# Reformer attention on one core: rotations copied to SBUF, search counts on ScalarE, and a new order of a group's work

## The chip, the cores and the metric

The kernel runs on one core of one Trainium2 chip. The metric is the device time of one execution in microseconds, from a program that does everything in one launch. Three runs of the kernel before took 1902.82, 1910.98 and 1924.89 us, so the median is 1910.98. A separate profiled execution took 1902.62 us; its span, from the first to the last instruction, is 1900.8 us.

The core has TensorE (matmul, PE in the profile, its weight loads PEld), VectorE (DVE), ScalarE (ACT), GpSimd (POOL) and the DMA queues (SP and others). Every engine works through its own queue in the written order; semaphores order one engine's work against another's.

## The reference, cut to what matters

The model is a small language-model tower on 32 sequences of 256 tokens with width 128. Embedding and position are followed by two reversible layers (LSH attention and a feed-forward), a gated recurrence and a mixture of eight experts. The change concerns only the LSH attention of the second layer:

```
qk = (x @ Wqk) in 8 heads of 16;  v = (x @ Wv) likewise
rot = einsum('bhsd,hrdk->bhrsk', qk, rots)             # 4 hashes, 32 directions each
buckets = argmax(concatenate([rot, -rot], -1), -1)     # 64 buckets
order = argsort(buckets);  inv = argsort(order)        # stable
sqk, sv = gather by order, in chunks of CS = 64 tokens
k = sqk / (norm(sqk) + 1e-6)
kk, vv = each chunk beside the one before it
scores = einsum('bhrcwd,bhrcud->bhrcwu', sqk, kk) / sqrt(16)
out = softmax(scores) @ vv, put back by inv, mean over the 4 hashes, @ Wo
```

## The kernel before

**How the sort is avoided.** Nothing is gathered. For each sequence the kernel finds the chunk number (0 to 3) of every token in every hash, and then computes the scores of all token pairs, their exponentials, and weights that are nonzero only where two tokens lie in the same or in neighbouring chunks. The chunk number needs the bucket of each token and three thresholds: the buckets at ranks 64, 128 and 192.

**The tiling.** A *batch* is one sequence (256 tokens, two tiles of 128). A *group* is four batches (`GB = 4`), so there are eight groups; 4 batches x 8 heads x 4 hashes are 128 rows, which is why the search is made for a whole group at once. `run` (L533) writes groups 0 to 5 as a loop of two groups and groups 6 and 7 after it. Each engine has a function `step(g, u, b, more, front)` that writes its part of batch `b` of group `g`; `more` means that there is a group after this one, `front` that there is one after that.

**The front of a group** (`front_in` L975, `project` L737, `take_qv` L984, `squares` L562, `take_qk` L1002, `guards` L567, `turn_qk` L761): ScalarE normalizes the inputs, TensorE transposes and projects them, ScalarE puts queries and values in their places and takes the square root of the norms, VectorE scales the keys, TensorE turns queries and keys so that the head's width lies on the partitions, and ScalarE copies both from PSUM.

**The hash pass** of a batch (`rotate` L769, `extremes` L580, `mark` L594, `turn_hits` L778, `take_hits` L1016, `index` L789, `take_keys` L1022): TensorE multiplies with the random directions into the four upper PSUM banks; VectorE reduces them twice (largest and smallest of 32), picks the winner and marks where it stands, all three big ones read from PSUM; the marks are turned on TensorE, copied by ScalarE, and another matmul makes of them the bucket numbers (`keys`). As VectorE reads PSUM until the marks are made, the next score matmuls, which need the same four banks, wait for `mark`.

**The search** (L601): for each of six bits VectorE compares the 256 bucket numbers with three candidates, each compare with a sum, and corrects the thresholds (L616 to L625). After the bits a tail (L628 to L641) makes the chunk numbers with running sums. `one_hots` (L644) makes them one-hot.

**The batch itself**: `scores` (L806) in two halves, each followed by a ScalarE exponential (`exps` L1011); `turn_c`, `take_c`, `windows`, `take_windows` for the chunks; `sums` (L824), `window_sum`, `denominators`, `invert`, `spread_r`, `back`, `spread` (this one writes `wm`, L670), which give each token's weight; then `fill` (L848) puts the weights for two heads at a time into PSUM, `weigh` (L653) multiplies the exponentials with them, `attend` (L861) and `output` (L870) finish, and `residual` (L672) adds to `x1` and takes statistics.

**The order.** In batches 0 to 2 the chain of the next batch's weights runs beside the hash pass of batch `b + 1` of the next group. Between the groups (batch 3) there stand, on VectorE, the whole search with the front's pieces put between its bits, then the one-hots and hash pass 0 of the group after. `start_group` (L932) is TensorE's part of it. The first scores of a batch are computed one step ahead.

## Time and profile before

| | |
|---|---|
| profiled execution | 1902.62 us |
| its span | 1900.8 us |
| runs | 1902.82, 1910.98, 1924.89 us |
| mean granted TensorE clock | 0.778 |
| busy, share of span | PE 66%, PEld 48%, DVE 61%, ACT 36%, POOL 18% |
| attention, from its first instruction to its last | about 198.7 to 1118 us |

The page gives busy time by engine and by group of instructions. The timeline lists instructions in order of time: start, duration, engine, line, operation, what it writes and reads, how often, and in brackets how long the engine was idle before and which engine's instruction released it. A line with x4 or x16 merges that many. Idle time of an engine that doesn't set the end costs nothing. The granted clock is a share of full speed: 1.00 is the higher of TensorE's two levels (2.4 GHz), 0.5 the lower.

### The profile page before, as it was taken

How to read it: one execution, taken by the hardware profiler on the slowest of the kernel's cores; microseconds unless marked ns; L12 is line 12 of the kernel's file. 1: busy time of each engine (PE TensorE's matmuls, PEld its weight loads, DVE VectorE, ACT ScalarE, POOL GpSimd, SP SyncE). 2: the span in 40 equal slices, each digit the busy share in tenths (PEclk: the TensorE clock that was granted, in tenths of full speed). 3: DMA queues.
4: the chain of work that ended last, by engine and by line, in shares of the span. 5: the costliest groups of instructions: out<-in, count | busy, mean ns of one | idle time of the engine just before them, and what ended most of it. 6: DMA issues, size and time to landing. Idle time of an engine off the chain costs nothing. (4 is left out here: it accounts for less than half of the span.)

```text
span 1900.8 us, 29626 instructions
## 1 busy us (share of the span) xinstructions
PE 1263.9 (66%) x10289; PEld 919.1 (48%) x10289; DVE 1161.1 (61%) x2623; ACT 693.0 (36%) x1071; POOL 345.3 (18%) x380
## 2 busy tenths in 40 slices
PE   4489356858687786858684779966581238687850
PEld 2257344636455554636453436733280126576750
DVE  1343566778777776777778445369947588433324
ACT  2244243445435353445542324433320036333320
POOL 6640000000000000000000047022200000377760
PEclk9789756979878786879887879987755555699995
DMA  3210000000000000000000000040031000433329
GB/s 67 36 21 1 6 0 1 2 1 2 1 2 1 1 2 2 1 1 2 1 1 1 1 12 0 0 180 0 0 89 11 0 0 0 62 78 77 76 45 265
DMA packets 61038, 49.81 MB, mean 26 GB/s; under 512 B 15872, under 2 KB 54784, under 8 KB 59904
## 3 DMA queue, kind: packets, MB, share of 16 engines
q1 hardware_dynamic: 45440, 28.77, 5.1%
q0 software_dynamic: 7168, 15.35, 4.9%
q10 hardware_dynamic: 8320, 4.19, 0.7%
q8 instruction: 73, 1.20, 0.3%
q14 instruction: 37, 0.30, 0.1%
HBM read 25.75 MB, written 22.54 MB: 25 GB/s over the span
## 5 line engine op out<-in xcount | busy, mean ns | idle before, releaser
L657 DVE TENSOR_TENSOR at_ee<-ps,at_ee 128x1024 f32<-128x1024 f32 x128 | 150.9, 1220 | 65.1 <-PE ps L856 62.9
L1115 POOL CAST at_cp<-at_cn 128x128 f32<-128x128 bf16 x64 | 16.8, 296 | 930.0 <-DVE at_cn L650 733.6
L1013 ACT ACTIVATE at_ee<-ps 128x2048 f32<-128x2048 f32 x64 | 120.1, 1877 | 72.8 <-PE ps L809 72.4
L433 ACT ACTIVATE f_ht<-ps,b1c 128x512 f32<-128x512 f32 x128 | 88.0, 687 | 122.1 <-PE ps L387 122.1
L387 PE MATMUL ps<-f_lt,f_w 128*128 128x512 f32 x256 | 126.7, 641 | 7.5 <-ACT f_lt L427 7.5
L1739 POOL DMA_INDIRECT ex_xg<-expert_rows,gather_i x80 | 77.6, 970 | 292.9 <-POOLq L1667 268.8
L856 PE MATMUL ps<-at_wm,at_ctm 32*128 32x256 f32 x1024 | 109.1, 434 | 29.6 <-DVE at_wm L670 18.5
L396 PE MATMUL ps<-f_w,f_ht 128*128 128x128 f32 x1024 | 118.9, 275 | 0.0
L1868 ACT ACTIVATE ex_ht<-ps,ex_bs 128x256 f32<-128x256 f32 x160 | 66.3, 471 | 141.3 <-PE ps L1823 110.8
L396 PEld LDWEIGHTS ps<-f_w,f_ht 128*128 128x128 f32 x1024 | 116.9, 192 | 1.9 <-issue 1.9
L809 PE MATMUL ps<-at_qf,at_kf 32*128 32x256 f32 x1024 | 87.4, 461 | 41.1 <-ACT at_ee L1013 26.1
L584 DVE TENSOR_REDUCE at_hi<-ps 128x64 f32<-128x2048 f32 x32 | 73.3, 2292 | 42.3 <-PE ps L773 42.3
L856 PEld LDWEIGHTS ps<-at_wm,at_ctm 32*128 32x128 f32 x1024 | 71.1, 203 | 57.8 <-DVE at_ee L657 27.5
L830 PE MATMUL ps<-at_ee,at_cp 128*32 128x256 f32 x1024 | 91.0, 516 | 5.2 <-ACT at_mt L1037 5.2
L1654 PE MATMUL ps<-ro_pay,ro_oh_lo 128*128 (+1 forms) x512 | 66.7, 194 | 30.8 <-DVE ro_oh_lo L1627 29.4
L1748 POOL DMA_INDIRECT expert_out<-ex_yw,ex_scat x80 | 79.1, 988 | 34.6 <-issue 20.1
L809 PEld LDWEIGHTS ps<-at_qf,at_kf 32*128 32x128 f32 x1024 | 59.8, 221 | 51.5 <-ACT at_ee L1013 29.1
L1018 ACT ACTIVATE at_hits_t<-ps 128x2048 bf16<-128x2048 bf16 x32 | 60.1, 1877 | 64.8 <-PE ps L785 64.8
L1836 PE MATMUL ps<-ex_we,ex_ht 128*128 128x128 f32 x640 | 81.7, 283 | 0.0
L387 PEld LDWEIGHTS ps<-f_lt,f_w 128*128 128x128 f32 x256 | 50.2, 207 | 62.4 <-issue 52.4
L1823 PE MATMUL ps<-ex_xt,ex_we 128*128 128x256 f32 x320 | 79.0, 391 | 1.0 <-DVE ex_xt L1759 1.0
L1836 PEld LDWEIGHTS ps<-ex_we,ex_ht 128*128 128x128 f32 x640 | 77.9, 199 | 0.2
(253 smaller groups left out, 2666.4 us busy)
## 6 DMA issues: line engine op xcount, KB each, us to landing
expert_out<-re_zero SPq DMA_DIRECT2D x8, 1024.0 KB, 10.7
fin_y<-expert_out SPq DMA_DIRECT2D x16, 512.0 KB, 6.2
expert_rows<-ro_xh SPq DMA_DIRECT2D x16, 256.0 KB, 2.3
ex_we<-in_ew_dram SPq DMA_DIRECT2D x16, 256.0 KB, 4.0
out_dram<-x ACTq DMA_DIRECT2D x8, 512.0 KB, 5.8
ex_xg<-expert_rows,gather_i POOLq DMA_INDIRECT x80, 3.6
expert_out<-ex_yw,ex_scat POOLq DMA_INDIRECT x80, 2.3
x<-in_emb_dram,ids POOLq DMA_INDIRECT x64, 3.3
```

Of the source, the lines that this page charges most:

```text
L387: nc.tensor.matmul(ps[:, H0 + c, :], w1[:, c * P:(c + 1) * P], lt[:, u, :], start=True, stop=True).then_inc(s_h, 1)
L396: ins = nc.tensor.matmul(ps[:, Y0 + u, t * P:(t + 1) * P], ht[:, u, c, t * P:(t + 1) * P], w2[:, c, :], start=(c == 0), stop=(c == FC - 1))
L433: nc.scalar.activation(ht[:, u, c, :], ps[:, H0 + c, :], ACT.Gelu_apprx_tanh, bias=b1c[:, layer, c:c + 1]).then_inc(s_ht, 1)
L657: nc.vector.tensor_tensor(e2, ps[:, j:j + 2, :].rearrange("p b w -> p (b w)"), e2, ALU.mult)\
L809: ins = nc.tensor.matmul(ps[:, 4 + j, e * S:(e + 1) * S], kf[32 * j:32 * j + 32, v, e, b * S + t * P:b * S + (t + 1) * P], qf[32 * j:32 * ...
L830: ins = nc.tensor.matmul(d_ps[32 * j:32 * j + 32, :], cp[:, b % 2, t, h, :], ee[:, b % 2, t, h, :], start=(i == 0), stop=(i == 3))
L856: ins = nc.tensor.matmul(ps[:, j, e * S:(e + 1) * S], ctm[32 * j:32 * j + 32, e, t * P:(t + 1) * P], wm[32 * j:32 * j + 32, :], start=True ...
L1013: nc.scalar.activation(ee[:, b % 2, t, :, :].rearrange("p h w -> p (h w)"), ps[:, 4:8, :].rearrange("p b w -> p (b w)"), ACT.Exp).then_inc ...
L1739: nc.gpsimd.indirect_dma_start(out=xg[:, n % NBUF, t, :], out_offset=None, in_=rows_dram, in_offset=bass.IndirectOffsetOnAxis(ap=gather_i[ ...
L1748: nc.gpsimd.indirect_dma_start(out=y_dram, in_=yw[:, m % NBUF, t, :], in_offset=None, out_offset=bass.IndirectOffsetOnAxis(ap=scat[:, m % ...
L1823: ins = nc.tensor.matmul(ps[:, 2 + 2 * (j % 2) + c // 2, c % 2 * S:(c % 2 + 1) * S], we1[:, e % 2, c * P:(c + 1) * P], xt[:, j % 2, :], st ...
L1836: ins = nc.tensor.matmul(ps[:, 6 + j % 2, t * P:(t + 1) * P], ht[:, j % 2, c, t * P:(t + 1) * P], we2[:, u, c, :], start=(c == 0), stop=(c ...
```

## The change

All engines' `step` functions and the code around them are rewritten; what is computed stays the same.

- The rotations are copied from PSUM to an SBUF tile `rsb` by ScalarE (`take_rot`); VectorE's three big operations of a hash pass read that. There is one `rsb`, so a copy waits for the marks of the pass before. `mark` and `turn_hits` come in two halves.
- The search's three counts a bit are made by ScalarE as sums of signs (`counts`); VectorE's `update` corrects the thresholds. The order on ScalarE puts other work between the counts.
- Keys are scaled in place of the queries once these are turned (`scale_keys`), so `k_tm` and its memset go.
- The front of the group after next is written in the third batch up to `take_qv`, and the rest into the turnover. Hash passes 0 and 1 of a group lie in the turnover, 2 and 3 in batches 0 and 1; the third batch has none.
- Both halves of a batch's scores are written in the step before it for batches 1 and 2; `window_sum`, `invert` and `spread` stand between the pieces of a hash pass.

```diff
-                lt = psb("lt", [P, TG * P])
-                k_tm = psb("k_tm", [P, TG * H, 32])
+                rsb = psb("rsb", [P, 2 * XR, NK])
+                lt = rsb[:].rearrange("p y k -> p (y k)")[:, 0:TG * P]
+                hits = psb("hits", [P, 2 * XR, NK], BF16)
...
 # VectorE
+                        def scale_keys(g):
+                            dve.wait_ge(s_qkt, g * 2 + 1)
...
+                        def highest(g, p):
+                            dve.wait_ge(s_rsb, g * GB + p + 1)
+                            nc.vector.tensor_reduce(hi[:], rsb[:], AX.X, ALU.max)
...
+                        def mark(g, p, half, first=False):
+                            m = g * GB + p
+                            if not first:
+                                dve.wait_ge(s_ht, m * 2 - 1 + half)
...
+                        def update(g, i):
+                            bit, got = NBUCKET >> (i + 1), counts_[i % 2]
+                            dve.wait_ge(s_cnt, g * 6 + i + 1)
+                            link(nc.vector.tensor_tensor(ok, got, C("signs"), ALU.is_ge))
+                            link(nc.vector.scalar_tensor_tensor(out=low, in0=ok, scalar=float(-bit), in1=low,
                                                                 op0=ALU.mult, op1=ALU.add))
+                            if bit > 1:
+                                nc.vector.tensor_scalar(cand, low, float(-(bit // 2)), None, ALU.add).then_inc(s_cand, 1)
+                            link(nc.vector.scalar_tensor_tensor(out=gone, in0=got, scalar=float(-S), in1=ok,
+                                                                op0=ALU.add, op1=ALU.mult))
+                            nc.vector.tensor_tensor(less, less, gone, ALU.min)
...
+                            elif b < 2 and more:
+                                p = b + 2
+                                highest(g + 1, p)
+                                lowest(g + 1, p)
                                 window_sum(n + 1)
+                                extreme(g + 1, p)
+                                invert(n + 1)
+                                mark(g + 1, p, 0)
+                                spread(n + 1)
+                                residual(n)
+                                mark(g + 1, p, 1)
+                                statistics(n)
...
+                        def turnover(g, v, n, ahead, done=None):
+                            weigh_done(0)
+                            begin(g)
+                                squares(ahead)
+                            weigh_done(1)
+                                guard_queries(ahead)
+                            update(g, 0)
+                            weigh_done(2)
+                            update(g, 1)
+                            weigh_done(3)
+                            update(g, 2)
+                                scale_keys(ahead)
+                            update(g, 3)
+                                residual(done)
+                                statistics(done)
+                                highest(ahead, 0)
+                            update(g, 4)
+                                lowest(ahead, 0)
+                            update(g, 5)
+                                extreme(ahead, 0)
+                                mark(ahead, 0, 0)
+                                mark(ahead, 0, 1)
+                            tail(g)
+                                highest(ahead, 1)
+                            one_hots(g, v)
+                                lowest(ahead, 1)
+                            window_sum(n)
+                                extreme(ahead, 1)
+                            invert(n)
+                                mark(ahead, 1, 0)
+                            spread(n)
+                                mark(ahead, 1, 1)
...
 # TensorE, step
+                            if more:
+                                pe.wait_ge(s_keys, (g + 1) * GB + b + 1)
                             fill(n, 0)
                             fill(n, 1)
+                            fill(n, 2)
...
+                            if b < 2:
+                                scores(n + 1, u, b + 1, 0)
+                            else:
+                                scores(n + 1, u, b + 1, 1)
                             fill(n, 3)
+                            turn_c(n + 1, u, b + 1)
+                                turn_hits(g + 1, p, 0)
+                            if b < 2:
+                                pe.wait_ge(s_exp, (n + 1) * 2 + 1)
+                                scores(n + 1, u, b + 1, 1)
+                            windows(n + 1)
+                            if b == 2 and front:
+                                turn_in(g + 2)
+                                turn_hits(g + 1, p, 1)
+                            sums(n + 1, b + 1)
+                            attend(n, u, b)
+                            denominators(n + 1)
+                            output(n)
+                            back(n + 1)
+                                index(g + 1, p)
+                            if b == 0 and more:
+                                rotate(g + 1, v, 3)
+                            if b == 1:
+                                scores(n + 2, u, 3, 0)
+                            if b == 2 and front:
+                                project(g + 2)
 # TensorE, turnover
+                                turn_queries(ahead)
+                                rotate(ahead, u, 0)
+                                pe.wait_ge(s_rsb, ahead * GB + 1)
+                            scores(n, v, 0, 0)
+                                attend(done, u, 3)
+                            scores(n, v, 0, 1)
+                                output(done)
+                                turn_keys(ahead)
+                                rotate(ahead, u, 1)
+                                turn_hits(ahead, 0, 0)
+                                turn_hits(ahead, 0, 1)
+                                index(ahead, 0)
                             turn_chunks(g)
                             turn_c(n, v, 0)
                             windows(n)
                             sums(n, 0)
                             denominators(n)
+                                rotate(ahead, u, 2)
                             back(n)
...
 # ScalarE
+                        def take_rot(g, p, first=False):
+                            m = g * GB + p
+                            act.wait_ge(s_rot, m + 1)
+                            if not first:
+                                act.wait_ge(s_hit, m * 2)
+                            nc.scalar.activation(rsb[:].rearrange("p y k -> p (y k)"), whole, ACT.Identity).then_inc(s_rsb, 1)
...
+                        def counts(g, i):
+                            act.wait_ge(s_cand, g * 6 + i + 1)
+                            got = thr[:, (2, 6)[i % 2], :]
+                            for k in range(3):
+                                ins = nc.scalar.activation(flags[:, k, :], rows, ACT.Sign, bias=thr[:, 1, k:k + 1],
+                                                           accum_out=got[:, k:k + 1])
+                            ins.then_inc(s_cnt, 1)
...
 # ScalarE, step: exps(.., 0), take_c, exps(.., 1) for b < 2; exps(.., 1), take_c for b == 2
+                            take_windows(n + 1)
+                            if b == 2 and front:
+                                take_lt(g + 2)
+                                take_hits(g + 1, p)
+                            take_o(n)
+                            spread_r(n + 1)
+                                take_keys(g + 1, p)
+                            if b == 0 and more:
+                                take_rot(g + 1, 3)
+                            if b == 1:
+                                exps(n + 2, 3, 0)
+                                    front_in(g + 2)
+                            if b == 2 and front:
+                                take_qv(g + 2, u, late=True)
 # ScalarE, turnover
+                            counts(g, 0)
+                                roots(ahead)
+                                take_turned(ahead, 0, qf[:, u, :, :])
+                            counts(g, 1)
+                                take_rot(ahead, 0)
+                            counts(g, 2)
+                            exps(n, 0, 0)
+                                take_o(done)
+                                    spread_v(v_late, u, 1)
+                            counts(g, 3)
+                            exps(n, 0, 1)
+                            counts(g, 4)
+                                take_turned(ahead, 1, kf[:, u, :, :])
+                            counts(g, 5)
+                                take_rot(ahead, 1)
+                                take_hits(ahead, 0)
+                                take_keys(ahead, 0)
+                            take_c(n, first=(done is None))
+                            take_windows(n)
+                            spread_r(n)
+                                take_rot(ahead, 2)
```

Before the first group, TensorE and ScalarE write the four hash passes of group 0 first, then the front of group 1, and then the last `take_hits(0, 3)` and `take_keys(0, 3)`; before the change those two came ahead of the front of group 1.

## Rows read from the trace of the kernel before

**Rows 1.** The page: busy us, share of the span and instructions of each engine.

```profile
PE 1263.9 (66%) x10289; PEld 919.1 (48%) x10289; DVE 1161.1 (61%) x2623; ACT 693.0 (36%) x1071; POOL 345.3 (18%) x380
```

**Rows 2.** Windows: stretch, length, busy of PE, PEld, DVE, ACT, POOL, clock, DMA.

```profile
448.22:464.92 16.70, 14.71 (x206) 10.52 (x204) 14.15 (x16) 8.51 (x10) 0.00 (x0) 1.00 0.01 2
...
482.20:534.71 52.51, 29.88 (x273) 21.79 (x275) 37.87 (x114) 22.99 (x33) 1.58 (x6) 0.77 0.01 2
...
1014.69:1055.20 40.51, 15.40 (x175) 9.33 (x179) 27.45 (x103) 8.52 (x10) 1.54 (x6) 0.71 0.00 1
```

**Rows 3.** Timeline of VectorE: `wm`, written at the end of a batch's chain.

```profile
428.82 0.43 DVE L670 TENSOR_TENSOR at_wm<-ps,at_mt 128x256 f32<-128x256 f32 x1 [2.72 <-PE ps L844]
...
480.54 0.42 DVE L670 TENSOR_TENSOR at_wm<-ps,at_mt 128x256 f32<-128x256 f32 x1 [0.16 <-PE ps L844]
...
531.36 0.42 DVE L670 TENSOR_TENSOR at_wm<-ps,at_mt 128x256 f32<-128x256 f32 x1 [2.79 <-PE ps L844]
...
589.06 0.42 DVE L670 TENSOR_TENSOR at_wm<-ps,at_mt 128x256 f32<-128x256 f32 x1
...
1053.54 0.42 DVE L670 TENSOR_TENSOR at_wm<-ps,at_mt 128x256 f32<-128x256 f32 x1 [1.25 <-PE ps L844]
...
1069.28 0.43 DVE L670 TENSOR_TENSOR at_wm<-ps,at_mt 128x256 f32<-128x256 f32 x1 [0.77 <-PE ps L844]
```

**Rows 4.** Timeline of all engines in and behind a batch.

```profile
455.29 1.93 PE L830 MATMUL ps<-at_ee,at_cp 128*32 128x256 f32 x32
...
465.82 1.88 ACT L1013 ACTIVATE at_ee<-ps 128x2048 f32<-128x2048 f32 x1 [1.38 <-PE ps L809]
...
469.07 0.84 ACT L1032 ACTIVATE at_ctm<-ps,const 128x256 f32<-128x256 bf16 x2 [1.37 <-PE ps L817]
...
477.84 0.63 PE L837 MATMUL ps<-const,at_ws 128*128 128x32 f32 x4
...
479.84 0.66 PE L844 MATMUL ps<-const,at_rx 128*128 128x128 f32 x4
...
481.02 1.16 PE L856 MATMUL ps<-at_wm,at_ctm 32*128 32x256 f32 x16 [0.52 <-DVE at_wm L670]
...
482.20 2.36 DVE L657 TENSOR_TENSOR at_ee<-ps,at_ee 128x1024 f32<-128x1024 f32 x2 [1.23 <-PE ps L856]
```

**Rows 5.** Groups of VectorE's instructions: names, shapes, count, busy, mean ns, idle.

```profile
L584 DVE TENSOR_REDUCE at_hi<-ps 128x64 f32<-128x2048 f32 x27 | 61.9, 2292 | 25.5 <-PE ps L773 25.5
...
L564 DVE TENSOR_REDUCE at_nrm<-at_xh 128x64 f32<-128x1024 f32 x6 | 7.3, 1220 | 13.2 <-ACT at_xh L992 13.2
```

**Rows 6.** Timeline of ScalarE in the turnover.

```profile
483.93 3.18 ACT L979 ACTIVATE at_xh<-x,at_nmr,rstd 128x128 f32 x8
...
500.01 1.28 ACT L1004 ACT_TABLE_LOAD   x1
```

**Rows 7.** Timeline of TensorE in the turnover.

```profile
494.59 3.72 PE L747 MATMUL ps<-at_wqv,at_lt 128*128 128x256 f32 x16 [0.43 <-ACT at_lt L987]
...
510.34 2.81 PE L756 MATMUL ps<-const,at_k_tm 128*128 128x128 f32 x16 [2.06 <-ACT at_qf L1007]
...
516.02 0.40 PE L803 MATMUL ps<-at_identb,at_chunk 128*128 128x128 bf16 x2 [2.87 <-DVE at_chunk L641]
...
520.87 3.64 PE L830 MATMUL ps<-at_ee,at_cp 128*32 128x256 f32 x32 [0.47 <-ACT at_mt L1037]
...
533.07 1.16 PE L856 MATMUL ps<-at_wm,at_ctm 32*128 32x256 f32 x16 [1.75 <-issue]
```

**Rows 8.** Timeline of VectorE: two counts, and the tail's first instruction.

```profile
489.39 0.48 DVE L618 TENSOR_SCALAR_CACHE_REDUCE at_flags<-at_rows,at_thr 128x256 bf16<-128x256 bf16 x1
...
489.79 0.08 DVE L618 DVE_READ_ACCUMULATOR at_flags<-at_rows,at_thr 128x1 f32 x1
...
508.88 0.16 DVE L628 TENSOR_TENSOR at_thr<-const,at_thr 128x3 f32<-128x3 f32 x1
```

**Rows 9.** Timeline of VectorE: the first search begins.

```profile
270.71 0.29 DVE L605 TENSOR_SCALAR at_kbits<-at_keys 128x256 int32<-128x256 int32 x1 [5.79 <-ACT at_keys L1024]
```

459 lines of the change are left out of this document (221 added, 238 removed).

## The prediction

> **What bounds the kernel now.** I read the page's engine totals first [rows 1]: no engine is busy for more than 66% of the span, so no total decides and the stage has to be read by itself. The change touches only `attention()`. The windows view cuts pieces out of that stage [rows 2]: in a batch that carries a hash pass VectorE is busy for 14.2 of 16.7 us, TensorE for 14.7, ScalarE for 8.5. In the stretch between two groups, which I call the turnover, VectorE is busy for 37.9 of 52.5 us, TensorE for 29.9, ScalarE for 23.0. So VectorE leads, with short gaps, but a chain of hand-overs lies right beside it: the turnover without a next group's front still takes 40.5 us with 27.5 busy on VectorE, and in the last group, which has no hash pass, the first batch takes 15.7 us from one `wm` (the end of a batch's chain) to the next [rows 3]. That row warns: taking work off VectorE can win about 1 us in a batch, since scores, exp, sums, denominators, inverse, spread and back follow one another whatever VectorE does.
>
> From `wm` at 428.82 to 480.54 three batches take 51.7 us, the turnover to 531.36 another 50.8; the next three batches take 57.7 [rows 3]. I work at the quick one: 102.5 a group, or 102.8 from fill to fill (16.7, 16.7, 17.3 and 52.05, the last from 481.02 to 533.07 [rows 4, 7], with some 1.2 at the loop's turn that only "issue" accounts for).
>
> **The new step, batches 0 and 1.** I follow the written order with the durations of rows 4; zero is the first fill matmul. Fill to first weigh takes 1.2 (481.02 to 482.20), a weigh 1.2. Fill 2 waits for weigh 0 (2.4). Both halves of the scores now sit in this step: scores 0 starts at 3.05 and takes 1.15, as 16 fill matmuls of the same shape do; its exp runs from 4.25 to 6.15 (1.88); then ScalarE takes the chunks (two pieces in 0.84 and a third, 1.1 in all: 7.4), and only then comes the exp of the other half, to 9.3. Sums wait for it: to 11.2 (1.93); attend, as many matmuls, to 13.1; from the denominators' start to `wm` 2.7 (477.84 to 480.54), with back 2.0 behind that start: 15.1. The fill used to come 0.5 after `wm`, so at 16.3. But the change puts `index` (1.15) and `rotate` or the next scores (1.0 to 1.15) on TensorE behind back (0.55) and ahead of the next fill: 15.1 + 0.55 + 1.15 + 1.0 = **17.8**. VectorE could weigh at 18.0 and gets its fill at 19.0, so TensorE's queue decides. Before: 16.7. Cost: **+1.1** in each of two batches.
>
> **The third batch** has no hash pass: VectorE is 7.4 us lighter (three scans of 2048 elements at 2.29 [rows 5] and small ones), and this gain isn't cashed. `front_in` (3.2 [rows 6]) stands ahead of the second exp on ScalarE and moves it to 5.2 to 7.1; chunks to 8.25, windows to 9.05; TensorE turns the inputs (1.0) and half the hits ahead of the sums, 10.05; attend 11.9, denominators 13.8, back 15.5 to 16.0; `index` 1.15; then `project`, 16 passes that took 3.7 with a wait in them [rows 7], stands ahead of the turnover's fills: 16.0 + 1.15 + 3.55 = **20.7** against 17.3 before: **+3.4**. Nothing covers it: it is in TensorE's own queue, and the turnover's weighs wait behind it.
>
> **The turnover**, zero at its first fill. What goes: 18 counts on VectorE, 0.40 from start to start [rows 8], 7.2 us. What comes: six hand-overs to ScalarE. The trace has no Sign with a sum. Bounds for three: below 3 x 0.40 = 1.2 (the spacing of `front_in`'s pieces, 3.18 for 8 [rows 6]); above 2.0, three of 0.49 with a sum's read of 0.17 each (the longer term from the same row without overlap, the read twice the 0.08 of VectorE [rows 8]). I take 1.5: the pieces overlap, but each has a read behind it.
> The Trainium skill (ScalarE: Activation LUTs, What ACT_TABLE_LOAD costs) gives 280 ns plus 0.833 ns an element with a pointer bias and 93 ns of overlap; by that, as an estimate, 256 elements are spaced 0.40, the lower end, and the sum would be 0.3 x 6 a group less.
>
> Now along ScalarE's and VectorE's queues: weigh 0 to 2.4, `rows` 3.4, counts 0 to 4.95, table load 1.28 [rows 6] and root to 6.55, guard 6.9; turned queries 2.8 (the second turn's, after a pause like this one [rows 7]) 9.5; `take_turned` 1.88 to 11.35, counts 1 to 12.9, rotate meanwhile to 13.4 at the lower clock, the copy of the rotations to 15.3, counts 2 to 16.8, table load and exp to 20.0, `ot` and the late values 1.1, counts 3 to 22.5, exp to 24.4, counts 4 to 25.9; turned keys from 24.5 to 26.8, taken by 28.7, counts 5 to 30.2, update 31.0, extreme and two half marks to 34.0, tail 7.3 (508.88 to 516.02, and one more small one [rows 8, 7]) 41.3. `highest` of the next pass stands ahead of the one-hots: 43.6, although the turned chunks are there at 41.8; one-hots, chunks and windows 3.5 (47.1); sums 3.64 as at 520.87, since TensorE had idled [rows 7], 50.75; from there to `wm` 2.7, with 0.35 for `rotate` (1.17) ahead of back, and 0.5: next fill at **54.3**, against 52.05. Cost **+2.3**. VectorE idles some 15 us of it, as before 14.6: only elsewhere, behind counts 1, 2 and 3 and behind the sums.
>
> A rule that speaks for the copies to SBUF: VectorE: DVE Perf Modes, Rules for kernel authors (the Trainium skill), says to copy a matmul's output out of PSUM if many operations read it. The same page has reductions at one element a cycle from either memory; with that the trace agrees, 1024 from SBUF 1.22 us, 2048 from PSUM 2.29 [rows 5]. By the first VectorE would win, by the rows it wins nothing; I give it 0.
>
> **A group:** 1.1 + 1.1 + 3.4 + 2.3 = 7.9, for groups 0 to 5 **+47**.
>
> **The rest.** Before the first group the last keys come out behind the whole front of group 1 instead of ahead of it. From the last mark to the search: `lt` 1.5, `project` cold 5, squares, queries and values 3.1, hits 2, `index` cold 1.9, keys 0.6, about 14 against 5.8 now [rows 9]. The search and what follows take about as long as now, when they hold a wait for the squares instead: **+8** (3 to 12; a memset fewer and the passes a little closer are in the lower end). Group 6: two batches +1.1, the third -1.3 (no front), its turnover 38 against 40.5: **-2**. Group 7, batches 0 and 1 with both scores inside: 17 to 22 against 15.7: **+6** (3 to 12). Other stages: nothing in them changes, 0. POOL's and SP's queues: nothing is moved past them.
>
> Sum 47 + 8 - 2 + 6 = **+59**. The profiled execution took 1902.6 us, so **1962 us**. That execution is at the low end of the three timed runs (1902.8, 1911.0, 1924.9), so a median may lie some 8 above the sum; the range has room for it.
>
> **Rivals.** (A) *VectorE stays the bound and only gets lighter.* Its busy time falls by 7.2 in each of eight turnovers, its gaps stay: 1902.6 - 58 = 1845. For it: its gaps in a batch are 2.5 us. Against: the last group's 15.7 without its work. Chance 0.13. (B) *A wash.* A second hash pass in the turnover fills the waits: VectorE's busy time there is 37.9 - 7.2 + 7.4 = 38.1, and if its 14.6 of idling shrink by the 5.6 that the batches lose, the time is 1900 to 1920. It decides where three counts (1.5) are shorter than the VectorE work written between them (1.2 to 2.5). Chance 0.15. (C) *Sign needs its own table.* Rows 6 have the load for the root; there is one more at the next exp, and none at Identity or Square. Were Sign in neither table, five more loads of 1.28 would fall in each of eight turnovers: +51, 2013. The Trainium skill (ScalarE: Activation LUTs, Table sets: the hidden batching unit) says that cheap functions are filler in every set; by that there is no further load. Chance 0.04. (D) *The lower clock meets a chain that now runs over TensorE.* Sums took 3.64 against 1.93 [rows 7, 4], and attend and scores would stretch likewise: 5 us a batch, where VectorE used to hide part (57.7 for three against 51.7 [rows 3]). 3 us more in two batches of each group: +36, 1998. Chance 0.10. My forecast: 0.58.
>
> Within 1% (1892 to 1930; the three runs, 1.2% apart, tell no less from no change) lies B. So faster 0.13, same 0.15, slower 0.72. Range 1905 to 2010: it takes in D, the upper cost of the counts (0.5 x 6 x 7 = 21) and most of B, and leaves out A and C.
>
> **What would show it.** Right: 17 to 18.5 in batches 0 and 1, 20 to 22 for the third, 53 to 56 of turnover; VectorE's idle time before the updates put down to ScalarE; TensorE's first fill waiting for its own queue alone. Wrong: a group under 103, a third batch under 17, or a turnover under 47, which would need the counts to run beside VectorE's work.

## The result and the profile after

Four runs of the changed kernel took 1975.29 to 1980.76 us, median 1980.35; four of the kernel before, beside them, had the median 1913.44. The ratio is 1.0342 (95% interval 1.0279 to 1.0406): slower. The profiled execution took 1980.72 us, with a span of 1978.9. That is 78.1 us more than the 1900.8 of before, where the prediction's sum had 59, and it is taken apart by `wm` (the end of a batch's chain) below.

The page's busy times:

```profile
PE 1276.0 (64%) x10289; PEld 918.9 (46%) x10289; DVE 1092.8 (55%) x2381; ACT 817.6 (41%) x1427; POOL 346.3 (17%) x380
```

Against [rows 1] VectorE is 68 us lighter, ScalarE 125 heavier, TensorE 12 heavier with the same number of matmuls: its mean granted clock was 0.765 where it was 0.778. So the change did what it says, and the time went the other way from VectorE's load.

Windows of the kernel after, from `wm` to `wm` (length, busy of PE, PEld, DVE, ACT, POOL, granted clock, DMA). The first two are a batch 0 and the batch 1 behind it, then batch 2, a turnover, and a batch 0 after the loop's turn:

```profile
680.42:702.12 21.70, 18.67 (x160) 12.39 (x161) 13.42 (x15) 9.54 (x11) 0.54 (x2) 0.61 0.00 1
...
702.12:719.74 17.62, 13.76 (x202) 10.01 (x201) 14.01 (x17) 10.13 (x12) 0.00 (x0) 1.00 0.01 2
719.74:737.32 17.58, 13.49 (x178) 10.12 (x178) 8.49 (x12) 12.75 (x21) 0.00 (x0) 1.00 0.00 1
737.32:796.32 59.00, 34.51 (x325) 23.02 (x324) 36.34 (x89) 31.94 (x64) 1.55 (x6) 0.74 0.00 1
796.32:818.22 21.90, 14.67 (x160) 10.53 (x161) 13.29 (x14) 9.54 (x11) 0.58 (x2) 0.77 0.01 3
```

Read the clock column beside the length. Batches 1 and 2 have the full clock and 17.6 us; batch 0 has fewer matmuls (160 against 202), a clock of 0.61, TensorE busy for 18.7 of 21.7 us, and is 4 longer. One of the quickest batches 0 of the kernel before had a clock of 0.89:

```profile
428.82:446.48 17.66, 16.10 (x201) 11.79 (x201) 14.18 (x16) 8.16 (x11) 0.53 (x2) 0.89 0.01 2
```

In batch 2 VectorE is busy for 8.5 of 17.6 us: its relief bought nothing. The turnover is 59.0 against about 52 before, with 1.5 us less work on VectorE than in [rows 2] and 9 more on ScalarE.

All 32 `wm` of both traces give this table (us, sums over the stretches):

| | before | after | difference | forecast |
|---|---|---|---|---|
| start to first `wm` | 321.2 | 332.3 | +11.0 | +8 |
| groups 0 to 5 | 640.2 | 696.2 | +56.0 | +47 |
| group 6 | 92.2 | 96.0 | +3.9 | -2 |
| group 7 | 48.1 | 55.0 | +6.9 | +6 |

The rest of the program gives the other 0.3 of the 78.1. Within the groups the batches 0 take 20.1 to 21.9 (before 17.7 to 21.4), batches 1 take 17.6 each (16.7, in two groups 19.1 to 19.3), batches 2 take 17.6 to 19.2 (17.4 to 19.0), and turnovers 58.8 to 59.3 (50.8 to 53.5).

The prediction counted from fill to fill. The timeline of TensorE has those fills:

```profile
680.95 2.21 PE L922 MATMUL ps<-at_wm,at_ctm 32*128 32x256 f32 x16 [0.56 <-issue]
...
704.09 1.15 PE L922 MATMUL ps<-at_wm,at_ctm 32*128 32x256 f32 x16
...
721.69 1.15 PE L922 MATMUL ps<-at_wm,at_ctm 32*128 32x256 f32 x16
...
738.30 3.72 PE L811 MATMUL ps<-at_wqv,at_rsb 128*128 128x256 f32 x16
741.95 1.16 PE L922 MATMUL ps<-at_wm,at_ctm 32*128 32x256 f32 x16
...
858.31 1.16 PE L922 MATMUL ps<-at_wm,at_ctm 32*128 32x256 f32 x16
...
913.05 2.21 PE L922 MATMUL ps<-at_wm,at_ctm 32*128 32x256 f32 x16 [0.56 <-issue]
```

Batch 0 took 23.1 (704.09 - 680.95), batch 1 17.6, batch 2 20.3 with the 3.7 of `project` right ahead of the last fill, and a turnover without the loop's turn 54.7 (858.31 to 913.05). In batch 0 a fill of 16 matmuls takes 2.21 in place of 1.15.

One group isn't all of them: batch 0 took 20.5 to 23.2, and the two turnovers that end in the loop's turn 57.7 and 57.8. The means over groups 0 to 5, from fill to fill, with the cost that the forecast gave each:

| | before | after | forecast for after | difference | forecast |
|---|---|---|---|---|---|
| batch 0 | 19.1 | 22.0 | 17.8 | +2.9 | +1.1 |
| batch 1 | 17.5 | 17.6 | 17.8 | +0.1 | +1.1 |
| batch 2 | 17.9 | 20.6 | 20.7 | +2.7 | +3.4 |
| turnover | 52.2 | 55.8 | 54.3 | +3.6 | +2.3 |
| a group | 106.7 | 116.0 | 110.6 | +9.3 | +7.9 |

Inside the turnover (timeline of all engines):

```profile
751.95 1.88 ACT L1109 ACTIVATE at_qf<-ps 128x2048 f32<-128x2048 f32 x1 [3.72 <-PE ps L820]
753.73 0.50 ACT L1122 ACTIVATE at_flags<-at_rows,at_thr 128x256 bf16<-128x256 bf16 x1
...
755.20 1.88 ACT L1116 ACTIVATE at_rsb<-ps 128x2048 f32<-128x2048 f32 x1
755.33 0.16 DVE L627 TENSOR_TENSOR at_thr<-at_thr,const 128x3 f32<-128x3 f32 x1 [4.08 <-ACT at_flags L1122]
...
757.13 2.09 PE L874 MATMUL ps<-at_qf,at_kf 32*128 32x256 f32 x16 [2.08 <-ACT at_rsb L1116]
759.15 3.59 PE L932 MATMUL ps<-at_ee,at_vp 128*32 128x256 f32 x32
...
765.31 0.16 DVE L627 TENSOR_TENSOR at_thr<-at_thr,const 128x3 f32<-128x3 f32 x1 [4.72 <-ACT at_flags L1122]
...
786.96 0.39 PE L882 MATMUL ps<-at_identb,at_cn 128*128 128x128 bf16 x2 [2.92 <-DVE at_cn L663]
...
789.51 3.64 PE L895 MATMUL ps<-at_ee,at_cp 128*32 128x256 f32 x32 [0.47 <-ACT at_mt L1152]
...
799.75 2.21 PE L922 MATMUL ps<-at_wm,at_ctm 32*128 32x256 f32 x16 [3.46 <-issue]
```

The second update on VectorE waits 4.08 us and the profile names the counts. But ScalarE itself stood idle for 3.72 just before, for the turned queries, and only then came the copy of the queries and the counts: the three counts take 1.5 us, what they stand behind is longer. Matmuls for scores, attend and sums run at 2.09, 3.59 and 3.64, at full clock 1.15, 1.9 and 1.93.

Groups of instructions (busy us, mean ns, idle before and its releasers):

```profile
L1122 ACT ACTIVATE at_flags<-at_rows,at_thr 128x256 bf16<-128x256 bf16 x144 | 71.1, 497 | 8.3 <-DVE at_rows L620 6.4 <-DVE at_thr L631 1.9
...
L1122 ACT ACTIVATION_READ_ACCUMULATOR at_flags<-at_rows,at_thr 128x1 f32 x144 | 27.3, 190 | 0.0
...
L1116 ACT ACTIVATE at_rsb<-ps 128x2048 f32<-128x2048 f32 x32 | 60.1, 1877 | 65.2 <-DVE at_hits L607 57.9 <-PE ps L839 7.3
...
L627 DVE TENSOR_TENSOR at_thr<-at_thr,const 128x3 f32<-128x3 f32 x48 | 7.7, 161 | 85.6 <-ACT at_flags L1122 84.4
...
L676 DVE TENSOR_TENSOR at_ws<-ps,at_mt 128x256 f32<-128x256 f32 x32 | 13.6, 424 | 115.8 <-PE ps L895 115.8
...
L586 DVE TENSOR_REDUCE at_hi<-at_rsb 128x64 f32<-128x2048 f32 x32 | 72.8, 2276 | 16.4 <-ACT at_rsb L1116 16.4
...
L1128 ACT ACT_TABLE_LOAD x7 | 9.0, 1283 | 0.1
...
L1105 ACT ACT_TABLE_LOAD x6 | 7.7, 1283 | 0.1
```

VectorE now waits 84 us where the counts come last and 116 for the sums. Its scan from SBUF takes 2276 ns, from PSUM it took 2292 [rows 5]: nothing gained, as forecast. A sign sum takes 0.50 and its read 0.19, and counts start 0.49 apart, so three take 1.48, against 1.5 taken. The Trainium skill (ScalarE: Activation LUTs, What ACT_TABLE_LOAD costs) gave 0.40 for the spacing, an estimate from its figures; the measured 0.49 decides. Loads stand only at the exp and the root, none at a Sign, so rival C is out; by the Trainium skill (ScalarE: Activation LUTs, Table sets: the hidden batching unit) cheap functions are filler in every set, and the trace agrees.

Ahead of the first group (timeline of VectorE), the search starts at 280.37 where it was 270.71 [rows 9], 9.7 later:

```profile
280.37 0.29 DVE L616 TENSOR_SCALAR at_kbits<-at_keys 128x256 int32<-128x256 int32 x1 [13.68 <-ACT at_keys L1139]
```

### The profile page after: what moved, and what is told of

Its sections match the earlier page's. It is cut to its first block and busy times, and to the rows that moved or that the text cites. A ratio compares the mean times of both kernels' runs of the same rounds, so it can differ in the third digit from the quotient of the medians.

```text
span 1978.9 us, 30001 instructions
## 1 busy us (share of the span) xinstructions
PE 1276.0 (64%) x10289; PEld 918.9 (46%) x10289; DVE 1092.8 (55%) x2381; ACT 817.6 (41%) x1427; POOL 346.3 (17%) x380
## 5 line engine op out<-in xcount | busy, mean ns | idle before, releaser
L922 PE MATMUL ps<-at_wm,at_ctm 32*128 32x256 f32 x1024 | 132.8, 466 | 62.1 <-DVE at_ee L670 50.6
L922 PEld LDWEIGHTS ps<-at_wm,at_ctm 32*128 32x128 f32 x1024 | 88.7, 223 | 90.3 <-DVE at_ee L670 68.8
L874 PE MATMUL ps<-at_qf,at_kf 32*128 32x256 f32 x1024 | 107.5, 495 | 26.0 <-ACT at_rsb L1116 14.4
L895 PE MATMUL ps<-at_ee,at_cp 128*32 128x256 f32 x1024 | 85.3, 491 | 23.4 <-ACT at_ee L1128 16.1
L874 PEld LDWEIGHTS ps<-at_qf,at_kf 32*128 32x128 f32 x1024 | 68.6, 234 | 40.4 <-ACT at_ee L1128 16.1
L1116 ACT ACTIVATE at_rsb<-ps 128x2048 f32<-128x2048 f32 x32 | 60.1, 1877 | 65.2 <-DVE at_hits L607 57.9
L586 DVE TENSOR_REDUCE at_hi<-at_rsb 128x64 f32<-128x2048 f32 x32 | 72.8, 2276 | 16.4 <-ACT at_rsb L1116 16.4
```

What stands on the lines that cost most here:

```text
L874: ins = nc.tensor.matmul(ps[:, 4 + j, e * S:(e + 1) * S], kf[32 * j:32 * j + 32, v, e, b * S + t * P:b * S + (t + 1) * P], qf[32 * j:32 * ...
L895: ins = nc.tensor.matmul(d_ps[32 * j:32 * j + 32, :], cp[:, b % 2, t, h, :], ee[:, b % 2, t, h, :], start=(i == 0), stop=(i == 3))
L922: ins = nc.tensor.matmul(ps[:, j, e * S:(e + 1) * S], ctm[32 * j:32 * j + 32, e, t * P:(t + 1) * P], wm[32 * j:32 * j + 32, :], start=True ...
```

## The experiments

Each ratio is against runs of the kernel before on the same chip; that of the kernel after is 1.0342. Differences under some 0.5% can't be told from nothing in the medians, so there the traces, of one execution each, carry the reading.

**1. `index` ahead of `back`.** Batches 0 to 2 of the kernel after:

```diff
-                            back(n + 1)
                             if more:
                                 index(g + 1, p)
+                            back(n + 1)
```

> The changed kernel with one edit: in batches 0 to 2 TensorE does index ahead of back instead of behind it. In the changed kernel's trace output ends about 0.5 us before back starts, so back would start some 0.6 later and the next fill, which now stands behind one operation instead of two, some 0.7 earlier. Theory (the next fill waits for TensorE's own queue): 0.7 in each of 21 batches, about -15 us, 1965. Rival (VectorE or ScalarE sets these batches, the queue behind back is slack): 0, 1980, or +10 because back is later.

Measured: 1979.57, ratio 1.0393 (1.036 to 1.0426), span 1975.7. In groups 0 to 5 the batches went 22.1, 17.25, 18.5 and the turnover 58.2, with the totals of after (116.0). This shift won nothing: 0.4 less in batch 1 and 0.8 less in the turnover came back as 0.7 more in batch 0 and 0.5 in batch 2.

**2. `project` behind the first two fills of the turnover.**

```diff
                             fill(n, 0)
                             fill(n, 1)
+                            if b == 3 and front:
+                                project(g + 2)
                             fill(n, 2)
```

> The changed kernel with one edit: project of the group after next stands behind the turnover's first two fills instead of ahead of them. Theory as in the prediction (project ahead of the fills costs its 3.7 us): -3.5 in each of six groups, -21 us, 1959. Rival (the turnover's chain runs through project itself: squares, root, turned queries, so weighing earlier wins nothing): 0 to +6 us, 1980 to 1986, with the root as late after the project as now.

Measured: 1998.18, ratio 1.0472 (1.044 to 1.0504). The weighs came earlier, and yet five of six turnovers took 62.7 to 62.9 in place of 59.0 (the sixth 61.6). TensorE's timeline shows why:

```profile
755.57 3.67 PE L820 MATMUL ps<-const,at_q_tm 128*128 128x128 f32 x16 [1.78 <-DVE at_q_tm L570]
```

The turned queries now wait for VectorE and stand 12.6 behind the last `wm` (742.94), against 11.2 in the kernel after (748.54 - 737.32); there they had no wait. `project` heads the chain squares, root, scaled queries, turned queries, and that chain, not the weighs, is what the turnover goes by. The later start accounts for 1.1 of the 3.5 in the mean; behind it the turned keys take 1.2 longer and the first rotations 0.9, at the lower clock (2.09 us for rotations that take 1.17 at the full one).

**3. `project` issued twice.**

```diff
-                                for t in range(4):
+                                for t in [0, 1, 2, 3] * 2:
```

> The kernel after with the 16 passes of `project` issued twice, 3.5 us more on TensorE at the end of the third batch of six groups, and twice before the first group. Theory (the prediction's: nothing covers `project`): +3.5 x 6 and 3 to 7 ahead of the first group, 24 to 28 over after, about 2006. Rival (the exp of the next block or ScalarE's takes cover it): under 8 over after. Second rival (it also keeps TensorE's clock up through the start of the turnover and gives back a part): +10 to +18.

Measured: 2008.42, ratio 1.051 (1.0483 to 1.0537), 28 over after. The six turnovers took 62.2 to 62.8, in the mean 3.6 more, and the first `wm` came 3.3 later. This is the "nothing covers it" of the prediction, in full: a microsecond put there is a microsecond of the kernel.

**4. Counts back on VectorE**, kernel after, `nc.scalar.activation(..., ACT.Sign, ...)` out and

```diff
+                            for k in range(3):
+                                ins = nc.vector.tensor_scalar(flags[:, k, :], rows, cand[:, k:k + 1], None, ALU.is_lt,
+                                                              ALU.add, accum_out=got[:, k:k + 1])
```

> The changed kernel with the counts back on VectorE, each three right before its update, in the same order otherwise. VectorE then has 7.2 us more in a turnover and ScalarE 9.4 less. Theory (ScalarE's queue is the turnover's chain, but VectorE lies close beside it: 30.8 us of work before the tail, which now starts at 34.4): -1.5 to -3 in each of eight turnovers, 1956 to 1968. Rival 1 (the hand-overs alone are what the change loses): VectorE uses the 10 us that it idles behind counts, -8 each, about 1920. Rival 2 (the counts on ScalarE are covered): VectorE gets the bound, +3 to +7 each, 2005 to 2035.

Measured: 1975.37, ratio 1.0359 (1.032 to 1.0397). No difference in the whole, but its parts differ. Turnovers took 59.6 to 62.3, in the mean 2.0 more than in the kernel after: up to the second exp they ran ahead of it, and then the last two updates' counts, 2.4 us, stood in VectorE's full queue ahead of the marks, and from the window sum to `wm` it took 1.0 more. Batches 0 took 1.8 less, batches 2 0.7 more, a group 0.9 more. And the first `wm` came at 326.1 instead of 332.3: the first search, which has the same front beside it, took 24.0 us up to its tail instead of 32.0. So the counts on ScalarE win some 1 us in a group and lose 6 ahead of the first; that the two balance is chance.

**5. One count instead of three.**

```diff
-                            for k in range(3):
+                            for k in range(1):
```

> The kernel after with one of the three sign sums of each update left out twice over (only the first threshold is counted, so the search finds wrong borders; the rest of the work is as it was): 0.98 us less on ScalarE for each of 48 updates. Theory (each update's counts are on the path, as the prediction's sum has them): 6 x 0.98 = 5.9 a turnover, 8 turnovers, 40 to 47 under after, about 1935. Rival (only the last two or three updates, and those of the search before the first group, are on the path): 15 to 25 under after. Second rival (counts are covered by VectorE's part of the turnover, as the run with the counts back on VectorE suggests): under 8.

This kernel leaves out two of the three sums and so finds wrong thresholds; the work around them is the same. Measured: 1973.99, ratio 1.0328 (1.0303 to 1.0352): 6 below after at most, where the prediction's sum would have 41 (0.98 x 6 x 7). Its groups:

```profile
L1123 ACT ACTIVATE at_flags<-at_rows,at_thr 128x256 bf16<-128x256 bf16 x48 | 24.0, 501 | 9.3 <-DVE at_rows L620 6.4 <-DVE at_thr L631 2.9
...
L627 DVE TENSOR_TENSOR at_thr<-at_thr,const 128x3 f32<-128x3 f32 x48 | 7.7, 161 | 82.8 <-ACT at_flags L1123 81.2
```

Two thirds of the counts are gone, and of the 84.4 us that VectorE waits "for counts" 81.2 are left. The row names the last releaser, but what is waited for stands ahead of it in ScalarE's queue: turned queries, a copy, an exp. In the turnovers with a front (58.7 to 60.3, in the mean 0.5 more) 1.0 of the 5.9 us shows: the first exp starts 0.6 sooner behind the scores before it, the second 0.5 sooner behind the first, while fills, rotations, turned keys and scans hide the rest. The window sum comes 0.6 sooner, and from there to `wm` it takes 4.2 in the mean in place of 3.0, as in four of the six turnovers the matmuls there run at the lower clock; run 7 shows such rows. Only group 6's turnover, which has no front, became shorter (37.1 against 40.6): there most of the counts are on the path.

**6. Each copy of the rotations made twice**, the second behind the first.

```diff
-                            nc.scalar.activation(rsb[:]..., whole, ACT.Identity).then_inc(s_rsb, 1)
+                            nc.scalar.activation(rsb[:]..., whole, ACT.Identity).then_inc(s_dup, 1)
+                            act.wait_ge(s_dup, m + 1)
+                            nc.scalar.activation(rsb[:]..., whole, ACT.Identity).then_inc(s_rsb, 1)
```

> The kernel after, with each copy of the rotations to SBUF made twice by ScalarE, the second behind the first: 1.97 us more for each of 32 copies. Prediction's working (copy 0 stands in ScalarE's queue of the turnover ahead of the second update's counts, copies 2 and 3 release the first half of the scores, copy 1 lies beside the search's tail): +1.9 and about +1.2 a group, so 20 to 28 us over the kernel after, near 2003. Rival (copies hidden everywhere): within 5 of after. Second rival (each copy on the path): +63, about 2043.

Measured: 2032.71, ratio 1.0625 (1.0601 to 1.0649), 52 over after, twice what I expected. In the means over groups 0 to 5, by `wm`: turnovers +3.5, batch 1 +3.7, batch 2 +0.6, batch 0 -0.5. The group of the score matmuls, and two rows of TensorE, the turned keys in a turnover and the first half of the scores in a batch 1:

```profile
L874 PE MATMUL ps<-at_qf,at_kf 32*128 32x256 f32 x1024 | 115.7, 553 | 38.5 <-ACT at_rsb L1118 32.4 <-ACT at_ee L1130 6.1
...
803.17 3.48 PE L820 MATMUL ps<-const,at_q_tm 128*128 128x128 f32 x16 [2.29 <-ACT at_ee L1130]
...
861.31 2.09 PE L874 MATMUL ps<-at_qf,at_kf 32*128 32x256 f32 x16 [0.67 <-ACT at_rsb L1118]
```

Scores wait 32.4 us for the copy, 14.4 in the kernel after, since they need the banks that it empties. Copy 0 costs about what I had said: the turned keys come 20.8 behind the turned queries in place of 18.6. But they take 3.48 where they took 1.97 in the kernel after, and everything up to the one-hots is then 3.6 later. In batch 1 the scores start 4.2 behind the first fill in place of 2.9, near the 1.2 that I had said; they take 2.09 at the lower clock in place of 1.15, and the batch ends 3.7 later. So the waits were priced rightly and the clock behind them wasn't: it doubled the bill. A copy that was meant to free PSUM early stands on the path itself at two of its four places. What the change would cost without the copies wasn't tried: VectorE would then hold the banks until the marks are made and another order is needed; nor was the copy tried alone in the kernel before.

**7. `one_hots` ahead of `highest`.**

```diff
-                            if ahead is not None:
-                                highest(ahead, 1)
                             one_hots(g, v)
                             if ahead is not None:
+                                highest(ahead, 1)
                                 lowest(ahead, 1)
```

> The kernel after with `one_hots` ahead of `highest` of the second hash pass on VectorE in the turnover. Theory (the prediction's: the scan of 2.3 in front delays the one-hots by 1.8, and chunks, windows and sums follow them): the turnover 1.5 to 1.8 shorter in seven groups, 10 to 14 under after, about 1967. Rival (the scans then stand in front of the window sums instead, and give the same time back): within 4 of after.

Measured: 1979.15, ratio 1.0365 (1.0313 to 1.0417): nothing. The prediction had this wait at 1.8 us a turnover, and the trace of after shows it (786.96, idle for 2.92 until the one-hots came). Turnovers stayed at 58.9 to 59.5. That is the rival's time, but not its cause. The sums start 50.3 to 51.0 behind the turnover's `wm` in place of 52.0 to 52.6, in the mean 1.6 sooner, and so does the window sum: the wait is gone, and the scans don't stand in front of the window sum. The time is lost between the window sum and the next `wm`, 4.75 in place of 3.03. TensorE in the kernel after, and then in this run, at the same place:

```profile
793.77 0.63 PE L902 MATMUL ps<-const,at_ws 128*128 128x32 f32 x4 [0.62 <-DVE at_ws L676]
794.33 1.17 PE L839 MATMUL ps<-at_rots,at_qf 16*128 16x128 f32 x32
795.58 0.71 PE L909 MATMUL ps<-const,at_ws 128*128 128x128 f32 x4
```
```profile
793.58 1.06 PE L901 MATMUL ps<-const,at_ws 128*128 128x32 f32 x4 [0.62 <-DVE at_ws L676]
794.57 2.09 PE L838 MATMUL ps<-at_rots,at_qf 16*128 16x128 f32 x32
796.60 1.22 PE L908 MATMUL ps<-const,at_ws 128*128 128x128 f32 x4
```

The same 40 matmuls run at the full clock there and at the lower one here. In the kernel after the clock had risen by the time that they came; with everything 1.6 sooner it hadn't. So the wait was on the path, and the clock took back what its end gave.

**8. Counts on ScalarE alone**, in the kernel before. Sign sums as in the change, in ScalarE's queue so:

```diff
+                                    counts(g + 1, 1)
                                     exps(n + 1, 0, 0)
+                                    counts(g + 1, 2)
                                     exps(n + 1, 0, 1)
                                 take_o(n)
                                 take_qv(g + 2, u)
+                                    counts(g + 1, 3)
+                                    counts(g + 1, 4)
                                 take_qk(g + 2, u)
+                                    counts(g + 1, 5)
```

> The kernel before with one part of the change alone: the counts of the search as sign sums on ScalarE (three in 1.57 instead of 1.2 on VectorE), put between the exps and the takes of ScalarE's queue where the search reaches them; three of the borders' links kept. Theory (nothing covers the search in the kernel before, so each of 48 updates pays 0.4 for the counts and 0.2 for the two hand-overs): +20 to +35, about 1940. Rival (VectorE waits for TensorE's front in the last two updates anyway, so only the first ones pay): +5 to +15. Second rival (the lighter VectorE wins): faster than before.

Measured: 2041.83, ratio 1.0698 (1.0636 to 1.0759), 134 us slower. All three expectations missed: the turnover took 70.3 to 70.9, 19 more. VectorE's timeline at the last update:

```profile
813.75 0.16 DVE L619 TENSOR_TENSOR at_thr<-at_thr,const 128x3 f32<-128x3 f32 x1 [9.79 <-ACT at_flags L1028]
```

The last counts stand behind two copies of turned queries and keys, each of which waits for TensorE. In the kernel before VectorE waits for the front for 2.1 us within the search; with the counts in one queue with the front, the search inherits its waits. The size belongs to the order that I chose; another might be cheaper, and wasn't tried. That a count waits for what stands ahead of it in ScalarE's queue is what run 5 shows too.

**9. Dummy matmuls in TensorE's waits, kernel after.** 53 bf16 matmuls of 256 columns in each turnover:

```diff
+                        def warm(bank, times):
+                            for _ in range(times):
+                                nc.tensor.matmul(ps[:, bank, 0:S], identb[:], wkey[:]..., start=True, stop=True)
```

> The changed kernel with added matmuls whose results nobody reads, in TensorE's waits of the turnover from the second rotate to the sums (16, 10, 6, 14, 5 and 2 of 128x256 bf16, 53 in all, a few us). Nothing else is changed. Theory (the first batch of a group takes 21.7 instead of 17.6 us and the sums 3.64 instead of 1.93 because TensorE had idled and runs at the lower clock): sums -1.7, first batch -4, seven times: -38 us, 1942. Rival (the slow first batch comes from the wait at the loop's turn or from something in its order): 0, 1980. Rival 2 (the added work delays what stands behind it): +1 to +2 a turnover, 1990.

Measured: 1962.07, ratio 1.0287 (1.0245 to 1.0329), clock 0.804 against 0.765. Windows of two batches 0:

```profile
440.53:462.27 21.74, 18.72 (x160) 12.42 (x161) 13.42 (x14) 9.54 (x11) 0.54 (x2) 0.61 0.00 1
672.21:691.05 18.84, 14.66 (x160) 10.51 (x161) 13.42 (x15) 9.55 (x11) 0.54 (x2) 0.82 0.00 1
```

Same work, and VectorE and ScalarE busy for as long; 0.61 or 0.82 makes 2.9 us. Of the first seven batches 0 four took 18.8 to 18.9 and three 21.7 to 22.0, hence half of what I expected. Two of those three stand behind the loop's turn, where TensorE waits 3.4 and 3.7 us with "issue" and where the kernel after had a clock of 0.76 and 0.77 already.

**10. The same in the kernel before.**

> The kernel before, with small dummy bf16 matmuls (256 columns each) put into the waits of TensorE between two groups, so that its clock does not fall there. Theory (the lower clock costs the kernel before about 5 us a group: its first batches of 17.7 to 21.4 and the sums at the lower clock go back to 16.7 and 1.9): about 30 to 35 us under before, 1870 to 1880, and the granted clock of the first batches at 0.9 or more. Rival (VectorE hides it in the kernel before): 1900 to 1912, no difference. Second rival (the dummies stand in front of matmuls that are waited for): slower than before by 10 or more.

Measured: 1893.86, ratio 0.9903 (0.987 to 0.9936): faster than both kernels, by half of what I expected. Windows of a batch 0:

```profile
637.35:654.19 16.84, 14.61 (x201) 10.44 (x201) 14.17 (x17) 9.46 (x12) 0.53 (x2) 1.00 0.00 1
```

With the clock at 1.00 batch 0 takes 16.84 in four of seven groups, where the kernel before had 17.7 at best (0.89); the two behind the loop's turn still take 20.0. Turnovers take 48.6 to 48.9 in four groups, where the quick ones of before take 50.8. On the other side batch 1 takes 19.1 to 19.3 in five groups instead of two.

**11. More of them in the kernel before**, 54 for 24 and 26 for 12.

> The kernel before with more dummy matmuls than in the first such run: 54 instead of 24 ahead of the turned queries and 26 instead of 12 ahead of the turned chunks, so that the wait of 4.0 and that of 2.4 are nearly filled. Theory (sums, rotations and turned queries of the turnover return to full clock, 3.64 to 1.93 for the sums alone): about 2 a turnover more than the first such run won, 1875 to 1882. Rival (the rows of the turnover with clock 0.7 to 0.8 stay where they are, as the fall comes from the later waits): 1890 to 1897. Second rival (the dummies now delay what is waited for): slower than 1897.

Measured: 1894.9, ratio 0.9917 (0.9889 to 0.9944): the first rival, no further gain. Windows around the one-hots and the sums, and TensorE's row of the sums:

```profile
516.50:520.00 3.50, 0.83 (x7) 0.52 (x7) 2.98 (x12) 0.00 (x0) 0.00 (x0) 1.00 0.00 0
520.00:528.00 8.00, 7.28 (x74) 3.93 (x74) 5.69 (x7) 1.49 (x4) 1.56 (x6) 0.57 0.01 2
```
```profile
522.87 3.64 PE L836 MATMUL ps<-at_ee,at_cp 128*32 128x256 f32 x32 [0.47 <-ACT at_mt L1048]
```

From 500 to 510 TensorE was now busy for 9.3 us of 10, at 1.00. Then it is busy for 0.83 of 3.5 us, still at 1.00, and the low clock comes after, in the busy stretch that follows: the sums still take 3.64. Here matmuls before a wait didn't help those behind it.

**12. Three edits together**, kernel after: counts on VectorE, dummies, `one_hots` first.

> The kernel after with three of the earlier edits at once: the counts back on VectorE, the dummy matmuls in the waits of the turnover, `one_hots` ahead of `highest`. Alone they gave -5, -18 and 0 against after. Theory (a chain over all engines whose parts are bound in turn, so edits add at most): 1955 to 1962, and still above the kernel before. Rival (with the clock up, the chain that is left runs over ScalarE, and the counts' 0.4 an update and the hand-overs come off in full): 1935 to 1945. Second rival (VectorE becomes the bound of the turnover and the dummies stand in its way): above 1970.

Measured: 1947.56, ratio 1.02 (1.0114 to 1.0285). Alone, against after, the three gave -5, -18 and -1; together -33. Turnovers took 56.2 to 56.8, and now the end of the wait of run 7 is kept: the sums run at the full clock, and so does what follows them.

```profile
761.30 1.93 PE L904 MATMUL ps<-at_ee,at_cp 128*32 128x256 f32 x32 [0.26 <-ACT at_mt L1162]
```

Windows of two batches 0, the second after the loop's turn:

```profile
432.22:448.48 16.26, 11.92 (x160) 8.41 (x161) 13.42 (x14) 9.54 (x11) 0.53 (x2) 1.00 0.01 2
541.23:564.14 22.91, 17.02 (x160) 11.94 (x161) 13.30 (x15) 9.54 (x11) 0.58 (x2) 0.70 0.01 3
```

This is batch 0 of the change at full clock: 16.3 from `wm` to `wm`, and from fill to fill (432.74 to 450.46) 17.7, against the 17.8 of the prediction. The written order of batch 0 was read rightly; it met a clock that it does not get in the kernel as changed. In time the result lies between theory and rival.

## Why the prediction held, and where it didn't

The median of 1980.35 lies 18 above the 1962 and inside the range, and slower was the likeliest outcome. That the sum came so near is in part luck. By the steps a group should have taken 110.6 and took 116.0, 32 us too little over six groups. But the sum added only each group's cost, to a total in which the groups of before take 106.7 in the mean, and that cost was reckoned from a group of 102.8. That takes back 23 of the 32. Step by step:

- **Batches 1** (17.8): 17.6. Right in length. As a cost it was not: +1.1 was counted from 16.7, and before the batches 1 took 17.5 in the mean, two of them 19.1 and 19.3 at a clock of 0.82. Of the part ascribed to `index` run 1 got back 0.4 here, and nothing in the whole.
- **Batches 0** (17.8): 20.5 to 23.2, in the mean 22.0, outside the 17 to 18.5 that the prediction named. **This step failed**, and it is the term that took durations of matmuls at full clock. The 16.7 it was compared with was misread as well: the quick group's batch 0 took 17.7, so that its four parts add up to 103.7 and not to 102.8. In the kernel after six of the eight batches 0 ran at a clock of 0.60 to 0.66. The two behind the loop's turn had 0.76 and 0.77, TensorE was busy there for 14.7 us as in the quick ones of run 9, and what is left of the length is mostly the wait at the turn. It is rival D's mechanism, in one batch a group in place of two, and 4.2 over the 17.8 in place of 3; runs 9 and 12 show the price (18.8 at 0.82, 16.3 at 1.00, from `wm` to `wm`). I held D at 0.10 as a case apart when it should have been a term: four groups of before already had a batch 0 of 19.3 to 21.4. As those are in the sum of before, the total missed by less, 9 us in groups 0 to 5.
- **Third batch** (20.7, "nothing covers it"): 20.6 in the mean. Right, and run 3 shows it: `project` once more costs its full length. Run 2 shows that it costs no less behind the fills, as the front's chain waits for it. VectorE's 7.4 us of relief was not cashed, as said.
- **Turnover** (54.3): 54.7 to 55.1 without the loop's turn, 57.7 and 57.8 with it. The chain of that sum lies within some 0.7 us of the trace of group 3 row for row, but one of its terms was argued wrongly. Counts were priced at 1.5 each on the path; run 5 shows that of the 5.9 us of two thirds of them 1.0 is on the path where a front is there, and that the rest of the time is that of turned queries, rotations, copies and exps around them. The order of the chain was copied step by step from ScalarE's queue with everything in it, and so its length didn't depend on which item was blamed. Copy 0 did belong to it (run 6), and the 1.8 behind `highest` too, though taking it out wins nothing while the clock comes up no sooner (runs 7 and 12).
- **Hand-over at the loop's turn**: 3.46 of "issue" against 1.75 [rows 7]. Not forecast; it falls twice in the loop. It lies in batch 0's window by `wm` and in the turnover's from fill to fill. What it is no run here tells.
- **Before the first group** (+8): +11.0, 9.7 of it before the search against the 8.2 of the forecast; in the range of 3 to 12. That the search takes about as long as before came out (1.4 more up to `wm`), but run 4 shows that it hides a cost: with the counts on VectorE the first `wm` comes 6.2 sooner.
- **Group 6** (-2): +3.9. The third batch gave -1.2 (16.05 against 17.28), but batch 0 again had the low clock (21.8 against 17.7), and the turnover stayed at 40.6. There I had expected 38; the counts are on its path (run 5: 37.1), but the three on ScalarE take 1.48 and two hand-overs where they took 1.2, and run 4, with them on VectorE, had 40.7 too. What keeps it there with either stays open.
- **Group 7** (+6): +6.9.

Of the rivals, A (VectorE gets lighter and wins) fell: VectorE is 68 us lighter and the kernel slower. B (a wash) had the right picture of the counts, mostly hidden in the work between them, but that cover was the front's matmuls and copies as well as VectorE's scans, and the turnover did not shrink. C fell with the rows of table loads.

## What to carry to other kernels

Work that is moved to another engine's queue inherits the waits that stand ahead of it there: in the kernel before this cost 19 us a turnover (run 8), in the changed one 8 us of the first search (run 4), and in both the profile blames the short counts. To price a new order, lay the whole chain out over all queues and then price its matmuls behind long waits at the lower clock, with the low-clock windows of the old kernel as a term of the sum, not as a tail risk. Before moving anything, try to double it: `project` twice cost its full 3.6 a turnover, each copy twice 1.6 for 1.9 in the mean, and two thirds of the counts left out gave next to nothing. And when the end of a wait wins nothing, look whether the clock behind it took the win back: that wait was on the path all the same.

## What the runs showed of the hardware that I had not expected

- The granted clock decides batch 0: the same 160 matmuls took 21.7 us at 0.61, 18.8 at 0.82 and 16.3 at 1.00, with VectorE at 13.4 and ScalarE at 9.5 busy in each.
- A wait can cost twice: in run 6 a wait of 1.3 us in a batch 1 brought 2.4 more at the lower clock, and one of 2.2 in a turnover 1.5 more.
- And its end can win nothing: in run 7 the sums started 1.6 us sooner, and 40 matmuls behind them took 1.06, 2.09 and 1.22 where they had taken 0.63, 1.17 and 0.71; the next `wm` came no sooner.
- Dummy matmuls in waits won 1% in the kernel before, at 24 ahead of the queries and a few more elsewhere; filling the longest wait altogether won no more, and the low clock came behind a later stretch of run 11 in which TensorE was busy for 0.83 of 3.5 us.
- A sum on ScalarE shows as an instruction of its own, a read of 190 ns behind each Sign; three counts still start 0.49 apart, as the read hides in the next one.
